# Last batch of a two-layer cross-attention kernel: PV ahead of y1, W_out accumulated onto y, work in quarters, the store in halves

## The edit

In the last batch, step 3 keeps y0 without an end to its accumulation and leaves out y1 and the first W_out product; PV and DN follow at once. VectorE multiplies PV of the second half by the mask on its way out of PSUM, ahead of the reciprocals; GpSimd does that multiplication for the first half (`mask_first`). W_out of the first half is then accumulated onto y0 in PSUM. The reciprocals are spread by a product in plain float32, without the split into two float32r parts. y1 comes next, in two quarters of 256 columns, and W_out of each quarter is accumulated onto it. One VectorE instruction adds mask times bias to each finished piece. y of the last batch is no longer copied to SBUF. The last output is scaled and stored in two halves. The mask of the last batch has its own buffer, loaded in batch 1, and the reloading of the shared one in the last batch is left out. The copy of the 0/1 entries to float32r during set-up is left out as well.

```diff
             def body(at):
                 if at.b() == B:
                     store(LAST)
-                    past(sp, normed, LAST, 1, 0, 0)
-                    sp.dma_start(out[B - 1], last_R).then_inc(stored, 16)
+                    for j in range(2):
+                        past(sp, normed, LAST, 1, 0, j)
+                        cols = slice(HALF * j, HALF * j + HALF)
+                        sp.dma_start(out[B - 1][:, cols], last_R[:, cols]).then_inc(stored, 16)
                     return
...
-                if back:
+                if back and not is_last(at):
                     evicted(sp, at, "wo1")
                     load_mask(at.b())
+                if at.b() == 1:
+                    sp.dma_start(last_mask[:], mask[B - 1].to_broadcast([C, T])).then_inc(last_mask_in, 16)
...
+            def mask_first(at):
+
+                pool.wait_ge(last_mask_in, 16)
+                past(pool, raw_out, at, 2, 0, 1)
+                nc.gpsimd.tensor_tensor(On[:, 0], On[:, 0], last_mask[:, 0:HALF], ALU.mult).then_inc(masked_first, 1)
...
                 spread_max(at, 2)
                 if back:
                     split_od(before(at), 1)
+                if is_last(at):
+                    mask_first(at)
                 spread_max(at, 3)
...
                 exps(at, 3, 0, 1, 2)
-                layer0(at, "y0")
+                if not is_last(at):
+                    layer0(at, "y0")
                 exps(at, 3, 3)
-                layer0(at, "y1")
+                if not is_last(at):
+                    layer0(at, "y1")
...
+            def last_sum(src, cols):
+
+                nc.vector.scalar_tensor_tensor(out=last_R[:, cols], in0=last_mask[:, cols], scalar=bo[:], in1=src, op0=ALU.mult, op1=ALU.add).then_inc(last_added, 1)
+
+            def last_bn(k, seen):
+
+                dve.wait_ge(last_added, seen)
+                nc.vector.bn_stats(last_stats[:, k, :], last_R[:, QT * k:QT * k + QT]).then_inc(last_stats_done, 1)
+
+            def last_masked(at):
+
+                dve.wait_ge(last_pv, 1)
+                past(dve, od_split, at, 2, -1, 2)
+                nc.vector.tensor_tensor(On[:, 1], PVb[:], last_mask[:, HALF:], ALU.mult).then_inc(last_raw, 1)
+
+            def last_normalise(k):
+
+                if k == 0:
+                    dve.wait_ge(last_raw, 1)
+                    dve.wait_ge(last_rb, 1)
+                cols = slice(QT * k, QT * k + QT)
+                nc.vector.tensor_tensor(On[:, 1, cols], On[:, 1, cols], MX[0][:, cols], ALU.mult).then_inc(last_norm, 1)
...
                 if at.b() == B:
-                    norm(before(LAST))
-                    recips(before(LAST), 1)
-                    last_recips()
-                    masked(LAST, last_R, 0)
-                    last_normalise()
-                    last_added(0)
-                    masked(LAST, last_R, 1)
-                    last_added(1)
+                    end = before(LAST)
+                    norm(end)
+                    last_masked(end)
+                    recips(end, 1)
+                    last_sum(take(dve, end, "y0")[:], slice(0, HALF))
+                    last_normalise(0)
+                    last_normalise(1)
+                    last_bn(0, 1)
+                    last_bn(1, 1)
+                    dve.wait_ge(last_part, 1)
+                    last_sum(last_home(0), slice(HALF, HALF + QT))
+                    last_bn(2, 2)
+                    dve.wait_ge(last_part, 2)
+                    last_sum(last_home(1), slice(HALF + QT, T))
+                    last_bn(3, 3)
                     norm(LAST)
-                    scale_out(LAST)
+                    last_scale(0)
+                    last_scale(1)
                     return
...
+            def last_broadcast():
+
+                pe.wait_ge(rden_done, 2 * B)
+                for part in range(4):
+                    ins = pe.matmul(MX[0][:, C * part:C * part + C], scatter[:, part], rc[:, 1], start=(part == 0), stop=True,
+                                    skip_group_check=True)
+                ins.then_inc(last_rb, 1)
+
+            def last_y(at):
+
+                put(pe, at, "y1")
+                for k in range(2):
+                    dst = last_home(k)
+                    cols = slice(HALF + QT * k, HALF + QT * k + QT)
+                    product(dst, WYh[:], WYl[:], Gh[:, at.par, cols], Gl[:, at.par, cols], stop=False)
+                    pe.matmul(dst, WYX[:], X[:, cols], start=False, stop=False)
+
+            def last_second(at, k):
+
+                pe.wait_ge(last_norm, k + 1)
+                pe.matmul(last_home(k), WO[:], On[:, 1, QT * k:QT * k + QT], start=False, stop=True).then_inc(last_part, 1)
...
                 if at.b() == B:
-                    broadcast(before(LAST), 1, LAST)
-                    last_product(1)
+                    end = before(LAST)
+                    last_first(end)
+                    last_broadcast()
+                    last_y(end)
+                    last_second(end, 0)
+                    last_second(end, 1)
                     return
...
-                        else:
+                        elif name != "y1" or more:
                             layer0(at, name)
-                    if is_last(at) and s + 1 == NQ:
-                        last_product(0)
                     outputs(at, s)
```

More of the change, by code:

```diff
@@ L35 @@
 BACK = ["wo0", "wo1"]
-END = ["wo0", "rb1", "wo1"]
 OUTS = {"V0": 2, "V1": 2}
 FIRST = 3 * C + 2 * D + CH + 2 * CH + HR + 5
-THIRD = C + 4 * C + 4
+THIRD = C + 4 * C
+QT = HALF // 2
 def names_of(b):
@@ L46, in names_of @@
     if b == B:
-        return END
+        return []
     return [name for name in ORDER if not (b == 0 and name in BACK) and not (b == B - 1 and name in FRONT)
@@ L83, in program @@
         gather = third[:, 0:C].rearrange("p (n m) -> p n m", n=4)
-        lower = third[:, 5 * C:5 * C + 1]
-        scatter = sb("scatter", [C, 4, C], F32R)
+        scatter = third[:, C:5 * C].rearrange("p (n m) -> p n m", n=4)
         WO = sb("WO", [C, C])
@@ L125, in program @@
         kept = nc.dram_tensor("kept", (2 * C, 2 * CH), F32, kind="Internal").ap()
-        rch, rcs = sb("rch", [C, 2 * CH], F32R), sb("rcs", [C, 2 * CH], F32R)
         On = sb("On", [C, 2, HALF])
@@ L129, in program @@
         R = sb("R", [C, T])
-        maskb = sb("maskb", [C, T])
-        stats, last_stats = sb("stats", [C, 2, 6]), sb("last_stats", [C, 2, 6])
+        maskb, last_mask = sb("maskb", [C, T]), sb("last_mask", [C, T])
+        stats, last_stats = sb("stats", [C, 2, 6]), sb("last_stats", [C, 4, 6])
         mv = sb("mv", [C, 2])
@@ L167, in program @@
         normalised = sem("normalised")
-        rden_done, rc_high, rc_split = sem("rden_done"), sem("rc_high"), sem("rc_split")
+        rden_done = sem("rden_done")
+        last_mask_in, masked_first = sem("last_mask_in"), sem("masked_first")
+        last_pv, last_raw, last_rb, last_norm = sem("last_pv"), sem("last_raw"), sem("last_rb"), sem("last_norm")
+        last_part, last_added = sem("last_part"), sem("last_added")
         wo_high, wo_rest = sem("wo_high"), sem("wo_rest")
@@ L226, in program, with last_home @@
         START, LAST = At(-1), At(B)
+        def last_home(k):
+            return misc[uses[B - 1, "y1"][0]][:, 0:QT] if k == 0 else MX[1][:, 0:QT]
         def nxt(at):
@@ L380, in _ @@
             batches(body)
-            sp.wait_ge(stored, 16 * B)
+            sp.wait_ge(stored, 16 * (B + 1))
         @block.gpsimd
@@ L540, in body @@
                 if at.b() == B:
-                    raw(before(LAST), 1)
                     return
@@ L613, in masked, with last_scale @@
                                                op0=ALU.add, op1=ALU.mult).then_inc(out_sem(at, f"wo{j}"), 1)
[L615 to L622, removed]
+            def last_sum(src, cols):
[13 more added lines that the diff above has]
+                nc.vector.tensor_tensor(On[:, 1, cols], On[:, 1, cols], MX[0][:, cols], ALU.mult).then_inc(last_norm, 1)
+            def last_scale(j):
+                if j == 0:
+                    past(dve, rstd_done, LAST, 1, 0, 0)
+                r = last_R[:, HALF * j:HALF * j + HALF]
+                nc.vector.tensor_scalar(r, r, mv[:, 0:1], rstd[:, 0:1], ALU.subtract, ALU.mult).then_inc(normed, 1)
             def tail(at, j):
@@ L634, in norm @@
                 if at.b() == B:
-                    dve.wait_ge(last_stats_done, 2)
+                    dve.wait_ge(last_stats_done, 4)
                     past(dve, normed, at, 1, -1, 0)
@@ L707, in recips @@
                 nc.vector.reciprocal(rc[:, j], DN[:, 0:2 * CH]).then_inc(rden_done, 1)
[L709 to L714, removed]
             def normalise(at, j):
@@ L719, in normalise @@
                 past(dve, rb_in[j], at, 16, 0, 16)
+                if is_last(at):
+                    dve.wait_ge(masked_first, 1)
                 nc.vector.tensor_tensor(On[:, j], On[:, j], rbs[:, j], ALU.mult).then_inc(normalised, 1)
```

(38 more changed lines are left out.)

## What the kernel has to compute

```python
# layer 0 gives x = y, (16, 128, 1024), float32; ctx is the context
qh, kh, vh = proj(ctx, Wq, bq), proj(ctx, Wk, bk), proj(ctx, Wv, bv)
scores = einsum('bnqhd,bnkhd->bnhqk', qh, kh) * scale + where(mask > 0, 0, NEG)
attn = softmax(scores)
out = einsum('bnhqk,bnkhd->bnqhd', attn, vh).reshape(N, T, C)
out = (out @ W_out.T + b_out).transpose(0, 2, 1) * masks
out = out + x
return (out - mean(out, axis=2)) * rsqrt(var(out, axis=2) + EPS)
```

## The kernel as it stood

| what | value |
|---|---|
| time, median of 3 (lowest to highest) | 450.27 us (448.56 to 450.30) |
| profiled execution, its time | 451.84 us |
| profiled execution, span | 450.0 us |
| TensorE busy | 422.4 us (94%) |
| VectorE busy | 320.5 us (71%) |
| ScalarE busy | 276.4 us (61%) |
| GpSimd busy | 266.8 us (59%) |
| chain that ended last, share of TensorE, VectorE | 86%, 6% |
| TensorE busy in 430 to 435, 435 to 440, 440 to 445, 445 to 450 us | 5.00, 2.68, 2.05, 0.00 us |

### Its profile

One profiled execution on the slowest core, in us unless ns is written; L12 is line 12 of the kernel. 1 busy time (PEld: TensorE's weight loads), 2 busy tenths in 40 slices (PEclk: granted clock), 3 DMA queues, 4 the chain that ended last, 5 costly groups with the idle time before them and its releaser, 6 DMA issues.

```text
span 450.0 us, 18171 instructions
## 1 busy us (share of the span) xinstructions
PE 422.4 (94%) x7712; PEld 314.3 (70%) x7712; DVE 320.5 (71%) x578; ACT 276.4 (61%) x644; POOL 266.8 (59%) x260
## 2 busy tenths in 40 slices
PE   4799999999999999999999999999999999999982
PEld 1576777777687776867777777777768677776750
DVE  6545677767777876776777677777767767785865
ACT  8566575757557574755757475575747567575540
POOL 3252666574676746557665745767566656746670
PEclk9999999999999999999999999999999999999995
DMA  6642444656455475555445555464756436454212
GB/s 216 237 166 87 136 172 140 217 171 194 170 151 188 133 239 167 183 182 190 155 150 218 170 192 166 128 213 144 233 165 208 160 82 249 143 189 153 99 71 93
DMA packets 29383, 75.60 MB, mean 168 GB/s; under 512 B 4408, under 2 KB 8632, under 8 KB 29304
## 3 DMA queue, kind: packets, MB, share of 16 engines
q1 hardware_dynamic: 29304, 74.46, 49.4%
HBM read 51.70 MB, written 10.42 MB: 138 GB/s over the span
## 4 chain that ended last, share of the span: by engine, by line
PE 86%; DVE 6%; issue 3%; ACT 2%; DMA 2%; POOLq 0%; POOL 0%; DVEq 0%
PE sc L922 14%; PE pv L944 8%; PE sc L930 7%; PE misc L818 7%; PE dn L955 7%; PE misc L828 6%; PE misc L853 6%; PE misc L875 6%; PE misc L819 5%; PE misc L820 5%; PE mx L912 3%; PE mx L908 3%; DVE Vz L686 2%; PE misc L837 2%; PE misc L834 1%
## 5 line engine op out<-in xcount | busy, mean ns | idle before, releaser
L399 POOL TENSOR_TENSOR mex<-nmx,i2b 128x512 bf16<-128x512 bf16 x128 | 132.5, 1056 | 112.8 <-DVE nmx L701 112.8
L536 ACT ACTIVATE PT<-sc,nb 128x256 f32<-128x256 f32 x256 | 109.2, 475 | 105.4 <-PE sc L930 105.0
L701 DVE TENSOR_REDUCE nmx<-mx 128x8 bf16<-128x512 f32 x128 | 82.3, 684 | 22.5 <-PE mx L912 22.1
L922 PE MATMUL sc<-Qz,ks 64*64 64x128 f32 x2048 | 71.3, 275 | 1.6 <-DVE nmx L701 1.5
L922 PEld LDWEIGHTS sc<-Qz,ks 64*64 64x64 f32 x2048 | 55.6, 132 | 14.4 <-issue 14.4
L412 POOL TENSOR_TENSOR Odl<-On,Odh 128x512 fp32r<-128x512 f32 x30 | 41.0, 1366 | 28.6 <-DVE Odh L730 28.6
L944 PEld LDWEIGHTS pv<-PT,Vz 128*32 128x32 f32 x2048 | 31.6, 109 | 22.4 <-ACT PT L536 12.1
L944 PE MATMUL pv<-PT,Vz 128*32 128x64 f32 x2048 | 42.2, 222 | 0.5 <-ACT PT L536 0.5
L407 POOL TENSOR_TENSOR R<-R,Y 128x512 f32<-128x512 f32 x30 | 38.2, 1274 | 5.6 <-DVE R L612 5.6
L281 POOL TENSOR_TENSOR Gl<-G,Gh 128x512 fp32r<-128x512 f32 x30 | 37.4, 1268 | 6.7 <-DVE Gh L737 6.7
L955 PE MATMUL dn<-PT,third 128*32 128x128 f32 x1024 | 40.4, 274 | 0.3 <-issue 0.2
(11 more groups left out here) (110 smaller groups left out, 804.2 us busy)
## 6 DMA issues: line engine op xcount, KB each, us to landing
G<-g_in SPq DMA_DIRECT2D x16, 512.0 KB, 4.3
XT<-xT_in SPq DMA_DIRECT2D x16, 512.0 KB, 5.4
GT<-gT_in SPq DMA_DIRECT2D x16, 512.0 KB, 6.9
Qz<-qs SPq DMA_DIRECT2D x64, 128.0 KB, 3.1
X<-x_in SPq DMA_DIRECT2D x16, 512.0 KB, 3.5
maskb<-mask_in SPq DMA_DIRECT2D x16, 512.0 KB, 4.6
rbs<-kept SPq DMA_DIRECT2D x31, 256.0 KB
y_out<-R SPq DMA_DIRECT2D x15, 512.0 KB, 5.2
```

The source lines that it names most:

```text
L399: nc.gpsimd.tensor_tensor(mex[:, n % 2, r], nmx[:, n % 2, r, :, None].to_broadcast([C, 2 * HR, CH]), i2b[:, None, :].to_broadcast([C, 2 * ...
L536: nc.scalar.activation(PT[:, n % 2, c].rearrange("p (r a) q -> p r (a q)", r=RG), SC[:, :, C * c:C * c + C], ACT.Exp, bias=nb[:, col:col + ...
L701: nc.vector.tensor_reduce(nmx[:, n % 2, r, :], MX[r][:].rearrange("p (h k) -> p h k", k=CH), AX_X, ALU.max, negate=True).then_inc(mx_taken, 1)
L922: pe.matmul(SC[o, r, C * c:C * c + C], ks[k, par, tokens(s, c)], slots(Qz[par][k, :, tokens(s, c)], e), start=(c == 0), stop=False, skip_g ...
```

## Timing with the edit

Faster: a run takes 0.65% less time than it did.

The kernel with the change takes 446.89 us (median of six runs, 445.36 to 447.73) and the kernel before, beside it, 449.67 us (six runs, 448.56 to 450.39). The ratio is 0.9935, with a 95% interval of 0.9911 to 0.9959: 2.8 us faster, between 1.8 and 4.0 us.

A forecast was written before the change was run, and what follows sets the result against it. TensorE was taken to set the pace up to about 437 us, then a chain of waiting engines. Savings of 2.1 + 2.0 + 0.1, about 4.2 us, gave 446.1 us, 8 times in 10 between 444.6 and 448.2 us.

The forecast's parts named there:

- Ahead of PV: Path to DN in the last step: y1 and first W_out product leave it, about 2.4 us; DN ends 2.1 us sooner.
- The give-back: Ahead of DN: GpSimd's mask product delays its later work and through it y0, 0.3 us given back.
- From DN to the last store issue: Chain of small steps after DN: estimated 7.9 us where it was 9.9 us, 2.0 us less.
- gaps and reciprocal: In the chain after DN: gaps put at 0.4 us, the reciprocal at 0.97 us.
- The plain broadcast: In the chain after DN: float32 broadcast of 512 columns, like the W_out product at full clock, 0.86 us.
- two quarters of W_out on TensorE: After y1: two quarters 0.86 us, where the half took 2.06 us; then one quarter of eviction and statistics, 0.8 us.
- The clock: End of the kernel: TensorE works almost without pause until W_out is done, so full clock, not the granted 0.52.
- The rival that the prediction named: Clock falls right after DN, later products take twice as long, y0 a further microsecond late: 451.5 us; slower, chance 0.03.
- The store by halves: Last output: storing it by halves may give 0.1 us.

## Afterwards

### Why the prediction was right in its direction, and too large

**The main cause.** The end of the kernel is 3.80 us shorter, counted from the last shift product (the last time that TensorE takes the score maxima from the scores, in step 3 of the last batch), and two parts of the change bring it in about equal shares. The first is the order. With nothing but y1 and the first W_out product moved behind PV and DN in the kernel before, the end became 1.82 us shorter: DN came 1.52 us sooner, TensorE did most of the moved work while it had stood waiting for the reciprocals, and its clock did not fall. The moved work outlasts that wait, though, so that the broadcast of the reciprocals came 0.76 us after they were ready. The second is the accumulation of W_out onto y in PSUM. With that alone undone in the changed kernel, the end became 2.01 us longer, because ScalarE's copy of y0 delayed the last exponential and with it PV, and because VectorE had to add y to every piece. The two add up to 3.83 us. Of the 2.01 us, about 0.90 come from the copy, ahead of the end of DN, and about 1.14 from behind it, where the additions are; the first part can be had without the accumulation: with the order alone and the copy moved behind the last exponential, in a single run, the end was 2.74 us shorter than before. What else the change holds (the plain broadcast, the mask taken ahead, the quarters, the store in halves) comes to about nothing together: the order alone ends 16.74 us after the start of the shift product, the changed kernel without the accumulation 16.77 us.

**Ahead of PV.** The prediction took 2.4 us of y1 and W_out from the path to DN, less 0.3 us given back by GpSimd's mask product, 2.1 us in all. Measured from the last shift product, DN ends at 3.57 us instead of 5.61 us: 2.04 us. The give-back was right in kind, and its way can be followed. GpSimd's additions for the batch before start 2.48 us ahead of the shift product in the kernel before (L407) and 2.04 us ahead of it in the kernel after. Before (timeline, start us, us, engine, line, operation):

```profile
428.96 2.51 POOL L407 TENSOR_TENSOR R<-R,Y 128x512 f32<-128x512 f32 x2
...
430.05 0.28 DVE L676 CAST WYh<-WYG 128x128 fp32r<-128x128 f32 x1
430.37 1.26 DVE L678 TENSOR_TENSOR WYl<-WYG,WYh 128x128 fp32r<-128x128 f32 x1
...
431.44 0.60 PE L930 MATMUL sc<-mex,bones 128*128 128x512 bf16 x2
...
431.77 0.51 PE L818 MATMUL misc<-Gh,WYh 128*128 128x512 f32 x1
```

After, with the mask product (L427) and the additions of the batch before (L416) on GpSimd:

```profile
425.67 1.28 POOL L427 TENSOR_TENSOR On<-On,last_mask 128x512 f32<-128x512 f32 x1
...
428.90 2.50 POOL L416 TENSOR_TENSOR R<-R,Y 128x512 f32<-128x512 f32 x2
...
429.54 0.72 DVE L715 CAST WYh<-WYG 128x128 fp32r<-128x128 f32 x1
...
430.30 1.25 DVE L717 TENSOR_TENSOR WYl<-WYG,WYh 128x128 fp32r<-128x128 f32 x1
...
430.94 0.61 PE L968 MATMUL sc<-mex,bones 128*128 128x512 bf16 x2
...
431.70 0.47 PE L854 MATMUL misc<-Gh,WYh 128*128 128x512 f32 x1
```

The mask product stands ahead of GpSimd's two additions, which so come 0.44 us later against the shift product; in the other kernels they start 2.04 or 2.05 us ahead of it wherever the mask product is there, and 2.48 or 2.49 us where it is not. VectorE's cast of the weights now takes 0.72 us instead of 0.28, its subtraction (WYl) ends just after the second addition in both kernels, and y0, which needs WYl, starts 0.76 us after the shift product instead of 0.33 us: 0.43 us. That the prediction had the sum right is in part luck, for it holds only by a second effect that it did not name. The old copy of y0 between the exponentials would have held PV back by 0.7 us; the fold of W_out onto y removed that copy. With the order alone changed in the kernel before, DN came only 1.5 us sooner; with that copy moved as well, 2.4 us; with the accumulation alone undone in the changed kernel, 1.1 us.

**From DN to the last store issue.** Forecast 7.9 us instead of 9.9; measured 8.5 us (434.51 to 443.0). Two terms of the sum were too small, by 0.94 us together, and gaps and reciprocal, put too high, took 0.45 us of that back. The plain broadcast was put at 0.86 us, like one W_out product of the same 512 columns; it took 1.16 us, as eight instructions of 128 columns. And the end was put together as two quarters of W_out on TensorE, 0.86 us, with one eviction out of PSUM and one statistic behind them, 0.8 us. In fact 2.30 us pass from the end of y1 (438.50) to the aggregate of the statistics (440.80): after the first quarter VectorE is the slower one, and its two evictions and two statistics of 0.4 to 0.5 us follow one another. With the second half done in one piece the end took 14.78 us, against 14.76.

**The clock.** The prediction held that TensorE keeps its full clock by having work, and it was right: the granted clock was 1.00 until the last product, and the visible W_out fell from 2.06 to 0.45 us, partly by the quarters' overlap. Products of no use added to the kernel before, to keep TensorE occupied and nothing else, brought the same product from 2.05 to 1.10 us and the end 0.97 us forward. The order alone gave the same 1.10 us, on the same place of the chain; so by this reckoning, which no run of its own shows, about 1.0 of its 1.82 us is the clock. The rival that the prediction named, a clock that falls right after DN, did not come; its terms add up to 5.6 us, which gives 451.7 and not the stated 451.5 us.

**The store by halves** was put at 0.1 us. From the last issue to the end are 2.7 us instead of 3.0, but from the aggregate to the last issue 2.2 us instead of 2.0, so it is about that. It was not tried alone, but from the aggregate to the end are 4.84 to 4.90 us in the four profiles with the store in halves and 5.02 to 5.05 us in the four without: about 0.15 us.

**The whole.** The forecast was 4.2 us less, 446.1 us; measured were 2.8 us less (1.8 to 4.0), 446.89 us, inside the forecast's range of 444.6 to 448.2 us. The step that was off is the sum of the chain behind DN, forecast 2.0 us shorter and 1.4 us shorter in fact, by the broadcast and by VectorE's work behind W_out; with it the forecast would have been 3.6 us, close to the 3.8 us by which the end of the trace is shorter. That the timed medians show 2.8 and not 3.8 us is within their interval. In eight profiles of these kernels the last shift product, with nearly the same work ahead of it, began anywhere between 429.8 and 434.2 us, and a difference of 1 us drowns in that. Whether something of the change costs time earlier, such as the mask load in batch 1, was not tried alone. The median time less the end of the kernel counted from the last shift product is 431.1 to 432.4 us in the kernels without that load and 431.9 to 432.4 us in those with it, so nothing earlier shows; a cost below about 1 us stays open.

### What to carry to other kernels

At the end of a program, give each engine its unfinished independent work for the time in which it would wait for another: here that hid W_out of the first half behind the reciprocals and the normalisation behind y1, and it kept TensorE's clock, which was worth 1.0 us by itself. Before such a reordering, look at what the other engines have queued between the same two points; a copy of 0.6 us on ScalarE, harmless while TensorE was busy, became the wait as soon as TensorE came sooner, and cost 0.9 us. Before the new work is put into a wait, compare its length with the wait: in the kernel before, 2.4 us of products in a wait of 2.0 us held the broadcast back. Cutting the last piece smaller brought nothing here, where the engine behind it is itself the slower one: quarters and one half ended 0.02 us apart.

### What the runs showed of the hardware

VectorE's cast and subtraction of the weights waited for GpSimd. The subtraction takes 291 to 294 ns in the other batches and 1251 ns in the last, where GpSimd's additions run beside it (instructions of this source line, duration ns min/median/max):

```profile
L717 DVE TENSOR_TENSOR WYl<-WYG,WYh x16: 291/292/1251, 38.3 to 430.3; 128x128 fp32r<-128x128 f32 x16
```

It ends 0.15 us after GpSimd's second addition (431.55 and 431.40 us). The cast takes 0.23 us in the first batch, where no GpSimd instruction runs beside it, and 1.07 us as the median of all sixteen; in the last but one it ends 0.09 us after one of GpSimd's additions (408.81 and 408.72 us). The Trainium skill, "SBUF — State Buffer", section "Who interferes with whom", says that a VectorE instruction with two inputs in SBUF contends with a GpSimd instruction that reads SBUF, as does a copy or cast in a two-port mode, and that whichever began first holds the shared ports for its whole length while the other waits. The trace agrees with this for the subtraction; for the cast it shows the wait, and not the mode.

The granted clock stood at 1.00 or 0.50 in nearly every half microsecond of the tails, with a value between only where it fell. The two levels are 2.4 and 1.2 GHz; one W_out product of 512 columns took 1.10 us at the first and 2.05 us at the second. In the kernel before the fall came at about 440.2 us (1.00 up to 440.0 us, 0.66 in the half microsecond behind it, then 0.50), after TensorE had been idle from 437.05 us apart from a broadcast of 0.63 us; in none of the kernels with the changed order did it come before the last product. The Trainium skill, "TensorE: Matmul & The Clock Gate", section "What's actually happening", says that the clock of an idle engine is halved, and only halved; the rows agree.

Splitting the reciprocals into two float32r parts had cost VectorE 0.43 + 0.35 us and left a broadcast of 0.63 us on TensorE, 1.41 us in all; in the kernel with the order alone changed they took 0.23 + 0.35 + 0.66 us, 1.24 us. The plain float32 broadcast, without a split, takes 1.16 us, and VectorE is free meanwhile for the eviction of the first half (435.61 to 436.35 us).
